# One-hot matrices by scalar comparisons, and three VectorE operands moved to PSUM, in a four-layer graph network

### What does this kernel compute?

```python
# N = 6250 nodes, E = 100000 edges sorted by dst, 128 features
edge_index = jnp.stack([src, dst])
# first layer: gathered rows times edge factors
msg = (x @ W)[src] * (edge_attr @ edge_w)
x = layernorm(x + segment_sum(msg, dst) + b)
# second layer: rows of the edge's relation, weighted
msg = einsum('ni,rio->nro', x, weight)[src, edge_types] * edge_weight[:, None]
x = layernorm(x + relu(segment_sum(msg, dst) + bias))
# third layer: an MLP on both ends gives each edge a weight
h = gelu(concat([x[src], x[dst]]) @ mlp_w1 + mlp_b1)
ew = sigmoid(h @ mlp_w2 + mlp_b2)[:, 0]
deg = segment_sum(concat([ew, ones(N)]), concat([dst, arange(N)]))
dinv = rsqrt(deg)
# out = segment sum of (x @ conv_w)[row] * dinv[row] * ew * dinv[col], self loops too
x = layernorm(x + out + conv_b)
# fourth layer, four times: y = y + segment_sum(y[src], dst); y = relu(y @ W1 + b1) @ W2 + b2
x = layernorm(x + y)
```

### Which lines change?

In rounds 0 and 1 and in the MLP round a group's one-hots are made by eight `tensor_scalar` operations on 128 columns in place of one `tensor_tensor` on 1024. The target is a pointer scalar, one number to a partition, and in round 1 the weight is a second one in the same instruction. The node numbers are those of 0 to 127, in f16 (`iotaS`) for rounds 0 and 1 and in f32 (`iota`) for the MLP round; for that the targets are made relative to their group's base once, in the setup, by a matmul that spreads the bases over the partitions and a subtraction. Three constant operands of other `tensor_tensor` operations are copied to PSUM and read from there: `low_numbers`, `last_weights` and `block_numbers`. The marks of the later round (`row_marks`) stay one `tensor_tensor`.

```diff
+        def last_weights():
+            return ps4[:, 1024:1024 + HID]
+        def block_numbers():
+            return ps4[:, 1024 + HID:1024 + HID + NB]
+        def low_numbers():
+            return psS[0][:, 4 * P - HB:4 * P]
...
+            act.copy(last_weights(), w2r[:, :]).then_inc(k_ready, 1)
+            act.copy(block_numbers(), iota[:, 0:NB]).then_inc(k_ready, 1)
...
+            pe.matmul(psS[1][:, 0:NG], starts[:, 1, 0:P], rowf[:, 3, :], start=True, stop=True).then_inc(c_spread, 1)
...
+            link(dve.tensor_copy(low_numbers(), iota[:, 0:HB]))
             link(dve.tensor_copy(ti, dstf[:, 0:NG * TPG]))
+            dve.wait_ge(c_spread, 1)
+            by_group = dstf[:, :].rearrange("p (g j) -> p g j", j=TPG)
+            link(dve.tensor_tensor(by_group, by_group, psS[1][:, 0:NG].unsqueeze(2).broadcast_to([P, NG, TPG]), ALU.subtract))
...
-                    link(dve.tensor_tensor(one, iota[:, 0:HB].unsqueeze(1).broadcast_to(spanof),
+                    link(dve.tensor_tensor(one, low_numbers().unsqueeze(1).broadcast_to(spanof),
...
-            def compare(b, base, w, it):
-                return dve.tensor_tensor(tiles(onehot[:, b, :]), iota[:, window(base, w)].unsqueeze(1).broadcast_to([P, TPG, P]),
-                                         columns(dstf, it, b), ALU.is_equal)
-
-            def make_onehots(b, base, w, it, raw_count, weights):
-                if weights is None:
-                    compare(b, base, w, it).then_inc(r_oh[b], 1)
-                else:
-                    compare(b, base, w, it).then_inc(r_ohraw[b], 1)
-                    dve.wait_ge(r_ohraw[b], raw_count + 1)
-                    dve.tensor_tensor(tiles(onehot[:, b, :]), tiles(onehot[:, b, :]), columns(weights, it, b),
-                                      ALU.mult).then_inc(r_oh[b], 1)
+            def column(table, it, b, j):
+                return table[:, bass.ds(it * (2 * TPG) + b * TPG + j, 1)]
+
+            def numbers(base, w, first):
+                return first[:, 0:P] if isinstance(w, int) and w == 0 else iota[:, window(base, w)]
+
+            def make_onehots(b, base, w, it, weights):
+                for j in range(TPG):
+                    to, target = onehot[:, b, j * P:(j + 1) * P], column(dstf, it, b, j)
+                    if weights is None:
+                        m = dve.tensor_scalar(to, numbers(base, w, iotaS), target, None, ALU.is_equal)
+                    else:
+                        m = dve.tensor_scalar(to, numbers(base, w, iotaS), target, column(weights, it, b, j),
+                                              ALU.is_equal, ALU.mult)
+                m.then_inc(r_oh[b], 1)
...
-                                  iota[:, 0:NB].unsqueeze(1).broadcast_to([P, TPG, NB]),
+                                  block_numbers().unsqueeze(1).broadcast_to([P, TPG, NB]),
...
             def compare16(b, base, w, it):
-                dve.tensor_tensor(tiles(ohN[:, b, :]), iota[:, window(base, w)].unsqueeze(1).broadcast_to([P, TPG, P]),
-                                  columns(dstf, it, b), ALU.is_equal).then_inc(m_oh[b], 1)
+                for j in range(TPG):
+                    m = dve.tensor_scalar(ohN[:, b, j * P:(j + 1) * P], numbers(base, w, iota), column(dstf, it, b, j),
+                                          None, ALU.is_equal)
+                m.then_inc(m_oh[b], 1)
...
-                dve.tensor_tensor(e3, e3, w2r[:, :].unsqueeze(1).broadcast_to([P, TPG, HID]), ALU.mult).then_inc(m_dot[b], 1)
+                dve.tensor_tensor(e3, e3, last_weights().unsqueeze(1).broadcast_to([P, TPG, HID]), ALU.mult).then_inc(m_dot[b], 1)
...
             def row_marks(b, base, w, pair):
-                dve.tensor_tensor(tiles(marked[b]), iota[:, window(base, w)].unsqueeze(1).broadcast_to([P, TPG, P]),
+                dve.tensor_tensor(tiles(marked[b]), numbers(base, w, iota).unsqueeze(1).broadcast_to([P, TPG, P]),
                                   columns(dstf, pair, b), ALU.is_equal).then_inc(r_oh[b], 1)
```

More of the change, by code:

```diff
@@ L203, in gnn_program @@
         nwini = sb("nwini", [1, 2], I32)
-        one11 = sb("one11", [1, 1])
         W0s = sb("W0s", [P, D])
@@ L265, in gnn_program @@
         s_gate = sem("s_gate")
-        r_ohraw = sem2("r_ohraw")
+        c_spread = sem("c_spread")
+        k_ready = sem("k_ready")
         r_oh = sem2("r_oh")
@@ L274, in gnn_program, with __init__ @@
         class Round:
-            def __init__(self, number, weighted, gathered, first):
+            def __init__(self, number, gathered, first):
                 self.g0 = number * NIT
-                self.w0 = weighted * NIT
                 self.gathered = gathered
@@ L284, in gnn_program @@
         r_land = [sem(f"r_land{k}") for k in range(NS)]
-        R0, R1, R2b, R3 = Round(0, 0, None, 0), Round(1, 0, None, 1), Round(2, 0, None, 0), Round(3, 0, m_gath, 0)
+        R0, R1, R2b, R3 = Round(0, None, 0), Round(1, None, 1), Round(2, None, 0), Round(3, m_gath, 0)
         USES = NG // NS
@@ L1662, in _ @@
             dve.memset(attr[:, :, :], 0.0)
-            dve.memset(starts[:, :, :], 0.0)
+            for k in (0, 2):
+                dve.memset(starts[:, k, :], 0.0)
             dve.memset(starti[:, :], 0)
@@ L1667, in _ @@
             dve.memset(srci[:, NG * TPG:], 0)
-            dve.memset(one11[:, :], 1.0)
+            dve.memset(starts[:, 1, 0:P], 1.0)
+            dve.memset(starts[:, 1, P:], 0.0)
             dve.memset(onec[:, :], 1.0).then_inc(s_fill, 1)
@@ L1870, in finish @@
                             with dve.Fori(1, more + 1) as w:
-                                make_onehots(b, base, w, pair, pair * nwin + w, weights)
+                                make_onehots(b, base, w, pair, weights)
                                 add_sums(b, base, w, q + w, q)
@@ L1875, in ring_round @@
                         pair = it * HALFB + n // 2
-                        make_onehots(b, load_base(pair, b), 0, pair, pair * nwin, weights)
+                        make_onehots(b, load_base(pair, b), 0, pair, weights)
                         if n0 is not None:
@@ L1898, in plain_groups @@
                     bases[g] = load_base(it, b)
-                    make_onehots(b, bases[g], 0, it, it + R.w0, weights)
+                    make_onehots(b, bases[g], 0, it, weights)
                     if n0 is not None:
@@ L1914, in round_ @@
                     q = (l * NIT + it + R.g0) * nwin
-                    qw = (it + R.w0) * nwin
                     for b in range(2):
@@ L1919, in round_ @@
                         bases.append(load_base(it, b))
-                        make_onehots(b, bases[b], 0, it, qw, weights)
+                        make_onehots(b, bases[b], 0, it, weights)
                     for b in range(2):
@@ L1924, in round_ @@
                             with dve.Fori(1, more + 1) as w:
-                                make_onehots(b, bases[b], w, it, qw + w, weights)
+                                make_onehots(b, bases[b], w, it, weights)
                                 add_sums(b, bases[b], w, q + w, q)
@@ L2072, in source_marks @@
                 dve.tensor_tensor(draft[b][:, GE:].rearrange("p (j s) -> p j s", s=NB),
-                                  iota[:, 0:NB].unsqueeze(1).broadcast_to([P, TPG, NB]),
+                                  block_numbers().unsqueeze(1).broadcast_to([P, TPG, NB]),
                                   srchi[:, bass.ds(pair * (2 * TPG) + b * TPG, TPG)].unsqueeze(2).broadcast_to([P, TPG, NB]),
                                   ALU.is_equal).then_inc(e_ohT[b], 1)
+            dve.wait_ge(k_ready, 2)
             def compare16(b, base, w, it):
-                dve.tensor_tensor(tiles(ohN[:, b, :]), iota[:, window(base, w)].unsqueeze(1).broadcast_to([P, TPG, P]),
-                                  columns(dstf, it, b), ALU.is_equal).then_inc(m_oh[b], 1)
+                for j in range(TPG):
+                    m = dve.tensor_scalar(ohN[:, b, j * P:(j + 1) * P], numbers(base, w, iota), column(dstf, it, b, j),
+                                          None, ALU.is_equal)
+                m.then_inc(m_oh[b], 1)
             def add_expanded(b, q, rows):
```

### What does the profiler show before the change?

One profiled execution on the slowest core, in us unless ns is written; L12 is line 12 of the kernel. 1 busy time (PEld: TensorE's weight loads), 2 busy tenths in 40 slices (PEclk: granted clock), 3 DMA queues, 4 the chain that ended last, 5 costly groups with the idle time before them and its releaser, 6 DMA issues. The chain is left out here.

```text
span 4963.1 us, 66383 instructions
## 1 busy us (share of the span) xinstructions
PE 3456.1 (70%) x22480; PEld 2273.3 (46%) x22480; DVE 2344.0 (47%) x5012; ACT 1326.7 (27%) x3052; POOL 2481.3 (50%) x2412
## 2 busy tenths in 40 slices
PE   3788888885677777653333333357769999999997
PEld 3455455543455555442222222256755555555554
DVE  6655555554556566634455444457771131310303
ACT  1232322332222222223444343446660010100101
POOL 3777777775777777757777777731100000000001
PEclk8999999997888888875555555569989999999998
DMA  3344344432333333326666666667757767678584
GB/s 96 104 122 123 122 125 130 133 122 91 92 101 98 101 93 101 101 85 177 190 186 189 186 186 190 189 205 245 242 206 298 299 228 298 252 274 315 212 314 143
DMA packets 509158, 863.91 MB, mean 174 GB/s; under 512 B 111675, under 2 KB 284775, under 8 KB 508868
## 3 DMA queue, kind: packets, MB, share of 16 engines
q1 hardware_dynamic: 345136, 545.24, 31.3%
q0 software_dynamic: 90496, 189.62, 15.4%
q10 hardware_dynamic: 73236, 125.49, 6.9%
HBM read 632.93 MB, written 227.18 MB: 173 GB/s over the span
## 5 line engine op out<-in xcount | busy, mean ns | idle before, releaser
L1592 PE MATMUL psS<-big,xsb 128*128 128x448 f16 x2744 | 971.0, 354 | 16.2 <-issue 8.5
L1592 PE MATMUL psA<-big,xsb 128*128 128x448 f16 x2744 | 970.7, 354 | 0.0
L759 POOL DMA_INDIRECT big<-axt_rows,srci x784 | 801.8, 1023 | 264.9 <-issue 231.8
L729 POOL DMA_INDIRECT big<-xw_rows,srci x784 | 779.3, 994 | 309.4 <-issue 238.6
L729 POOL DMA_INDIRECT big<-ht_rows,reli x784 | 788.6, 1006 | 274.5 <-issue 229.8
L1336 PE MATMUL psS<-big 128*128 128x128 f32 x3136 | 518.1, 334 | 307.4 <-DMA big<-ht_rows,reli 306.2
L1336 PEld LDWEIGHTS psS<-big 128*128 128x128 f32 x3136 | 487.8, 245 | 377.6 <-DMA big<-ht_rows,reli 342.5
L1472 PE MATMUL ps<-identh,xsb 128*128 128x128 bf16 x784 | 101.4, 310 | 598.9 <-DVE xsb L2078 598.9
L792 POOL DMA_DIRECT2D x_rows<-y x12 | 11.4, 946 | 959.6 <-DVE y L2335 938.6
L2292 DVE SCALAR_TENSOR_TENSOR acc<-psS,invs,acc 128x448 f32 x56 | 38.3, 684 | 912.0 <-PE psA L1592 912.0
L858 ACT CAST xsb<-ps 128x416 f16<-128x416 f32 x392 | 198.2, 506 | 759.3 <-PE ps L1373 759.3
(11 more groups left out here) (273 smaller groups left out, 4975.3 us busy)
## 6 DMA issues: line engine op xcount, KB each, us to landing
big<-A_rows SPq DMA_DIRECT2D x112, 2744.0 KB, 13.4
A_rows<-xsb ACTq DMA_DIRECT2D x196, 416.0 KB, 2.6
xg_rows<-big SPq DMA_DIRECT2D x98, 512.0 KB, 3.9
big<-xg_rows SPq DMA_DIRECT2D x98, 512.0 KB, 3.8
marks_rows<-big SPq DMA_DIRECT2D x98, 354.0 KB, 5.0
big<-marks_rows SPq DMA_DIRECT2D x98, 354.0 KB, 4.7
big<-srcq_list SPq DMA_DIRECT2D x98, 256.0 KB
ht_rows<-big ACTq DMA_DIRECT2D x28, 512.0 KB, 3.0
```

The source lines that it names most:

```text
L729: pool.indirect_dma_start(ring[g % len(ring)][:, j * D:(j + 1) * D], None, table[:, :], bass.IndirectOffsetOnAxis(ap=lists[:, g * TPG + j: ...
L759: pool.indirect_dma_start(wide[g % NS][:, j, :], None, axt_rows[:, :], bass.IndirectOffsetOnAxis(ap=srci[:, g * TPG + j:g * TPG + j + 1], ...
L1592: m = pe.matmul(sums, xs[:, t, k, :], Aring[:, r, :, t, :], start=(t == 0), stop=(t == NB - 1))
```

### How long did it take before?

| | |
|---|---|
| Median of 3 runs | 4975.8 us (4970.08 to 4977.36) |
| Profiled execution | 4964.99 us, span 4963.1 us, mean granted clock 0.823 |
| Busy | PE 3456.1 us (70%), DVE 2344.0 (47%), ACT 1326.7 (27%), POOL 2481.3 (50%) |
| L1813, one-hot comparison, rounds 0 and 1 (VectorE) | x196, mean 1224 ns |
| L1822, weighting product of the one-hots, round 1 (VectorE) | x98, mean 1225 ns |
| L2078, comparison to bf16, MLP round (VectorE) | x98, mean 1225 ns |
| L2097, product with the MLP's last weights (VectorE) | x98, mean 685 ns |
| L2072, block marks (VectorE) | x98, mean 559 ns |

### Did it help?

The kernel now needs 0.66% less time.

The changed kernel takes 4941.02 us (median of 9 runs, 4920.10 to 4955.59) against 4972.04 us for the kernel before (10 runs): a ratio of 0.9934, 95% interval 0.9917 to 0.9951. It is faster by about 31 us; the forecast was 4843 us. The changed kernel's times are spread over 35 us, those of before over 16 us.

A forecast was written before the change was run, and what follows sets the result against it. GpSimd's gathers were taken to bound the first two thirds; of 159 us excess, 135 us would be recovered, nearly all on the path, with about 2 us of setup largely hidden, giving 4843 us, between 4800 and 4900 us.

The forecast's parts named there:

- What bounds the kernel: First two thirds: GpSimd's 784 back-to-back gathers in each of three rounds set the pace, some 1020 us a round.
- What the old comparisons cost the gathers: Three gather rounds: excess over 0.94 us per gather is 42, 52 and 65 us, together 159 us; 135 us recovered.
- That scalar comparisons leave the gathers alone: Three gather rounds: a gather under a burst of scalar comparisons on 16-bit numbers keeps its 0.95 us.
- case for the other side: New one-hots: f32 scalar comparisons hold GpSimd, 188 us in against 135 us out, about 5030 us; slower given 0.06.
- VectorE's own time: Each group: eight scalar comparisons under 2.3 us, likely about 1.5 us, against 1.22 us (2.45 with weights); VectorE has room.

The follow-up runs named there:

- The two rounds' part alone: Changed kernel with the MLP round's comparison wide again and its two constants read from SBUF; rounds 0 and 1 as changed: 4998.18 us, ratio 1.0060.

### Why the prediction came out wrong

**What bounds the kernel: right.** The forecast took GpSimd's 784 back-to-back gathers in each of three rounds as the limit. The changed kernel's gathers took 54.6 us less and its span 51.6 us less in the profiled executions; with ten one-column memsets added per group, which removed the long stalls, the kernel came to 4847 us, with VectorE busier.

**What the old comparisons cost the gathers: right, a little high.** The forecast put 159 us of gather time down to VectorE's operations with two SBUF inputs and expected 135 us back. In the MLP round it had read 65 us of excess, and 57 us came back. With the whole change and one memset per group the kernel took 4851.71 against 4964.28 us, 113 us; with ten memsets per group 4846.99 against 4969.73 us, 123 us. Of the 42 us that it had read in round 0, 18 us were in the setup, where three gathers took 6.24 to 7.01 us under long comparisons, and 16 us of those came back with an operand in PSUM.

By the Trainium skill, page "SBUF — State Buffer", section "Who interferes with whom", a VectorE instruction with two SBUF inputs contends with a GpSimd instruction that reads SBUF. The traces agree: a gather took 1.57 us under the two-input comparison and 1.01 us under its successor, and 6.24 us under a comparison of 6.69 us with both inputs in SBUF, against 0.94 us with one of them in PSUM.

**That scalar comparisons leave the gathers alone: the step that failed.** The forecast put the price of the new operations to the gathers at nothing, from one gather of 0.95 us under five block one-hots, which had started 0.19 us ahead of them. Its case for the other side was that comparisons with f32 input or output hold GpSimd off, 0.08 us each; that is not what happened either. In the MLP round the step holds: eight comparisons from f32 to bf16, and gathers of 950 ns in the mean. In rounds 0 and 1 it does not. There the eight new one-hots run into the ten block one-hots, with only a small two-input product between, and a gather that is about at the seam can be held to the end of those ten: 37 gathers above 2 us, up to 3.35 us, 74 us beyond their normal time. That is more than the 52 us that the shorter stalls in these rounds fell by. Of 17 gathers that started 0.1 to 0.3 us ahead of the ten, as the forecast's one gather had, 7 were held; before the change 133 started there and none was. So what the gathers took beyond 0.94 us each went in these two rounds from 94 to 96 us in the profiled executions, where the forecast had all but some 20 us of it gone. The two rounds' part alone made the kernel slower, 4998.18 against 4969.73 us.

**The main cause** of the small gain is these eight scalar operations directly in front of ten more, which together hold gathers. With one memset of 0.06 us between the eight and the ten, and nothing else changed, no gather was above 2 us and the kernel took 4851.71 us, where the changed kernel takes 4941.02 us (two chips, whose kernels before took 4964.28 and 4972.04 us). The memset did not just move the gathers elsewhere: with it 65 started within 0.4 us after the first of the ten and none was held, without it 24 of 61 were. With seven of the eight left out the kernel took 4840.35 us. The small two-input product that stands at the seam is not the reason: moved to the front of the group, it left 38 long gathers and 4941.46 us.

The same page and section of the Trainium skill say that a VectorE operation in a 2-port mode, which `tensor_scalar` can enter, and a GpSimd operation exclude each other for the whole of whichever started first. By that rule alone a hold would end with one comparison, 0.3 us or so, and a memset in front of the ten would change nothing. The measurement decides: the held gathers sat out the rest of ten comparisons that took 2.6 us together, and with the memset none did. The page's section "A bandwidth-pool intuition that's wrong (but worth ruling out)" in the Trainium skill has a blocked transfer wait until about 115 ns after VectorE's end; here 22 of the 37 held gathers ended 0.12 us after the last of the ten, and 15 ended 0.82 us after it.

**VectorE's own time: right, and without effect.** The forecast gave eight one-hots under 2.3 us of VectorE's time and 1.5 us as likely. They took 1.7 to 2.2 us, and VectorE had room for them.

**What is open.** Why a gather slips between comparisons in most cases and not at this seam was not settled. The holds depend on when the gather starts: none of the 141 that started 0.5 to 1.5 us after the first of the ten was held. That this makes the spread of 35 us between executions (5 us with ten memsets) fits, and was not tested. It is also open how many operations it takes in front: with eight 37 gathers were held, with one a single one, and between them nothing was tried. Nor was their kind: all that stood there went from f16 to f32, and whether eight others in front, to a 16-bit type say, would hold gathers too is unknown. Nor is it known why the small product between the two runs does not help and the memset does.

### What carries over to other kernels?

Where GpSimd's gathers set the pace, price a VectorE change by the gathers' mean duration and by their longest ones, round by round, and not by VectorE's time. Take the two-SBUF operations out from under them, and look at what then stands next to each other: a long run of SBUF-to-SBUF scalar operations can hold a gather to its end, and one tiny memset between two such runs was worth 80 to 90 us here (113 us instead of 31 us below each chip's kernel before, 4851.71 against 4941.02 us outright). Look at the setup as well: one operand in PSUM was worth about 16 us there. Do not take one undisturbed overlap in the trace as proof for a longer run of the same operations.

### What did the runs show of the hardware beyond that?

- A held gather ended either 0.82 us after the last of the ten comparisons (15 of the 37, as the one of 3.27 us) or 0.12 us after it (22, as the one of 2.35 us), and nowhere between. That the first kind was stopped near its start and the second near its end is read from this against its normal 0.94 us.
- The ten comparisons took 2.58 or 2.59 us in all 37 cases in which they held a gather; their median over the changed kernel's 196 groups in rounds 0 and 1 is 2.83 us. So VectorE loses nothing while it holds a gather, and seems to pay where gathers pass.
- Contention seems to go the other way too. The MLP round's comparison of 1024 bf16 columns is unchanged by the edit, and went from 480 to 631 ns in the mean; VectorE had the time to spare.

```profile
L2094 DVE TENSOR_SCALAR big<-big,pcol 128x1024 bf16<-128x1024 bf16 x98 | 61.9, 631 | 0.0
```

Before, all 98 of them started while no gather ran, and took 480 ns each. In the changed kernel 78 started 0.5 to 0.6 us into a gather and took 650 ns in the mean, 16 started 0.1 us later and took 580 ns, and the few elsewhere 480 ns. That it waits for GpSimd is inferred from these positions; no run was made for it.
